# Type rows in two PSUM banks, and the edge-count table in 32 parts instead of 16, in layer 0 of a relational graph network

## The chip, the core and the metric

The kernel runs on one core of one Trainium2 chip. The metric is the device time of one execution in microseconds. Beside it stands a hardware profile of one execution: for each engine when each instruction began, how long it took, and what ended the wait ahead of it. TensorE is PE in the profile (PEld for its weight loads), VectorE is DVE, ScalarE is ACT, GpSimd is POOL and SyncE is SP. A q behind a name (DVEq) means the engine's queue, where register arithmetic, branches and table loads run between the engine's own operations.

## What is computed

3125 nodes with 256 features, 50,000 edges sorted by destination, each edge with a source and one of four types. A first small product and a LayerNorm come ahead; then four relational layers, each followed by LayerNorm, ELU and a residual; then a last residual and LayerNorm.

```python
def _rgcn_layer(X, W, root, bias, gamma, beta, src, dst, etype, inv_deg):
    h = jnp.einsum('ni,rio->rno', X, W)
    msg = h[etype, src] * inv_deg[:, None]
    agg = jax.ops.segment_sum(msg, dst, num_segments=X.shape[0])
    out = agg + X @ root + bias
    ...
    out = jax.nn.elu(out)
    return out + X
...
cnt = cnt.at[dst, edge_type].add(1.0)
inv_deg = 1.0 / jnp.maximum(cnt[dst, edge_type], 1.0)
for l in range(DEPTH):
    X = _rgcn_layer(X, weights[l], roots[l], biases[l], ln_gamma[l], ln_beta[l], src, dst, edge_type, inv_deg)
```

The change lies in the first of the four layers (layer 0).

## The kernel before, in words

Nodes stand in 25 tiles of 128 (NT = 25). Edges stand in chunks of 128, and four chunks make a group (J = 4). For each tile the kernel walks the groups whose edges end in the tile: 21 in tile 0, because the destinations are crowded at low numbers, then 9, 7, 6, 6, 5, 5, 5, and 4 or 3 from tile 8 on; 123 in all. Rows of messages are fetched by GpSimd (`gathers`, line 452), one indirect DMA per chunk of 128 edges, into a ring of 36 slots. A gather waits until the group that used its slot has been summed.

In layer 0 the weight of an edge (1 over the count of its destination and type) isn't known yet as a column. For each group TensorE runs one matmul (`select`, line 679) that writes a row of weights for each of the four chunks into the PSUM bank `rowb`: the type rows. VectorE then runs four operations (`find`, line 1389), one per chunk, which compare the destinations with the tile's node numbers, multiply by the type row, and write the matrix S; their sums also give the weight column (line 1395). TensorE then runs `four` (line 670): S times the fetched rows, added into the tile's accumulator. Since there is one bank `rowb`, `select` for the next group waits on `S_ready` until all four finds of the group before have read the bank. The groups of a tile between its first and its last run in a hardware loop; S has eight slots, but inside the loop the same four are used each time, so the find of chunk j also waits until `four` has used chunk j of the group before.

Layers 1 to 3 treat the edges into tile 0 in another way: by a table of counts from (source, type) to the 128 nodes of tile 0. Layer 0 builds this table. It is cut into windows of 8 destination nodes (WD = 8, 16 windows), and window w is built at the end of tile w (`windows_after`, tiles 0 to 15). For each chunk with edges into the window (a visit) VectorE makes two comparison matrices, `hot_key` of 128x800 (line 1316) and `hot_src` of 128x128 (line 1318), and TensorE multiplies them in two matmuls of 400 columns into the two banks of `pw` (line 634). There are two buffers for the matrices (VB = 2). ScalarE then copies the window out (line 812), and every two windows go to DRAM. Ahead of each window VectorE and TensorE each read three numbers from a table in SBUF (line 264): first chunk, end, and offset.

Order on each engine is the order of the program. At the end of tile t TensorE runs the last `four`, the product for the messages of tile t-2 (line 598), and the window; VectorE runs the last finds, LayerNorm and ELU of tile t-1 (`layer_norm_elu`, lines 1257 to 1445), the window, and then the finds of the first group of tile t+1. TensorE begins tile t+1 with `root_product` (line 659).

Of the kernel before, what the change touches and what calls it, by code (L numbers as in the profile page):

```python
# [8 lines left out]
ALU = mybir.AluOpType  # L9
ACT = mybir.ActivationFunctionType  # L10
AX = mybir.AxisListType

P = 128
N = 3125
D = 256
E = 50000
L = 4
R = 4
NT = -(-N // P)
NP = NT * P  # L20
J = 4
# [6 lines left out]
FIRST = 20  # L28
DT = 1
DN = DT * P  # L30
WD = 8
NW = DN // WD
TRC = NT * R
WQ = 2
VB = 2
WINDOWS = tuple(range(17))
PAIRS = -(-NT // 2)
ORDER = (*range(1, PAIRS + 2), 0, *range(PAIRS + 2, NT))
PLACE = tuple(ORDER.index(t) for t in range(NT))
# [17 lines left out]
ROW = P // J  # L57
# [17 lines left out]
def program(nc, x, src, dst, etype, eweight, weights, roots, biases, gammas, betas, out):  # L75
# [11 lines left out]
    with ctx:  # L87
# [15 lines left out]
        typ_rows = typ_rows_f.bitcast(BF16)  # L103
# [6 lines left out]
        stage = spare[:, 0:TRC * WD * WQ].rearrange("p (t d r) -> p t d r", t=NT, r=R)  # L110
# [123 lines left out]
        hp = [pb(f"hp{i}") for i in range(2)]  # L234
        rowb = pb("rowb")
        pw = ctx.enter_context(nc.psum_tensor("pw", [P, KH, 512], F32))
        dense = pw[:, 1, 0:DT * D]
        half_win = WD * TRC // 2
        cnt_ps = acc[0:NH, 0:P]

# [220 lines left out]
        def _(pe):  # L462
# [2 lines left out]
            pe.sem_inc(s["w_src_hot"], J)  # L465
            pe.sem_inc(s["w_mm"], 1)
            pe.sem_inc(s["cnt_mm"], 2)
            pe.sem_inc(s["S_ready"], 1)
            pe.sem_inc(s["inv_add"], 1 + J)
            pe.sem_inc(s["visit_mm"], VB)  # L470
            pe.wait_ge(s["made"], 1)
# [150 lines left out]
            def edge_pairs(w):  # L622

                first, end, off = window_visits(pe, w)
                if w > 0:
                    pe.wait_ge(s["win_out"], w)
                for k in range(2):
                    nc.tensor.matmul(pw[:, k, 0:half_win], zeros[:, 0:P], zeros[:, 0:1].to_broadcast([P, half_win]), start=True, stop=True)
                with pe.Fori(first, end) as c:
                    n = c + off  # L630
                    pe.wait_ge(s["hot_edges"], n + 1)
                    pe.sem_inc(s["passed"], 1)
                    for k in range(2):
                        m = nc.tensor.matmul(pw[:, k, 0:half_win], hot_src[:, bass.ds(n % VB, 1), :].rearrange("p b n -> p (b n)"),  # L634
                                             hot_key[:, bass.ds(n % VB, 1), k * half_win:(k + 1) * half_win].rearrange("p b n -> p (b n)"),
                                             start=False, stop=True, skip_group_check=True)
                    m.then_inc(s["visit_mm"], 1)
                nc.tensor.matmul(pw[:, 1, 0:1], zeros[:, 0:P], zeros[:, 0:1], start=False, stop=True, skip_group_check=True).then_inc(s["win_mm"], 1)

            pe.wait_ge(s["y_ready"], NT)  # L640
            nc.tensor.matmul(cnt_ps, zeros[:, 0:NH], zeros[:, 0:P], start=True, stop=True)
# [23 lines left out]
            def four(t, c, at, v, landed_at):  # L665

                for j in range(J):
                    pe.wait_ge(s["S_ready"], v + (j + 2))
                    pe.wait_ge(s["tiles_landed"], landed_at + (SLOTS + j + 1))
                    nc.tensor.matmul(accs[t % 2][:, 0:D], S[:, at * J + j, :],  # L670
                                     ring[:, bass.ds((c + j) % SLOTS, 1), :].rearrange("p a d -> p (a d)"),
                                     start=False, stop=True, skip_group_check=True).then_inc(s["agg_mm"], 1)

            def select(t, c, v):

                pe.wait_ge(s["sel_ready"], t + 1)
                pe.wait_ge(s["S_ready"], v + 1)
                pe.sem_inc(s["passed"], 1)
                nc.tensor.matmul(rowb[:], typ_rows[:, bass.ds(c * ROW, P)], inv_sel[:, t % 2, :, :].rearrange("p j n -> p (j n)"),  # L679
                                 start=True, stop=True).then_inc(s["t_sel"], J)  # L680

            def dense_start(l):
# [99 lines left out]
        def _(act):  # L782
# [21 lines left out]
            def window_out(w):  # L804

                at, q = w % WQ * WD, w // WQ
                if at == 0 and q > 0:
                    act.wait_ge(s["adj_saved"], q * 16)
                act.wait_ge(s["win_mm"], w + 1)
                for k in range(2):  # L810
                    d = at + k * WD // 2
                    m = nc.scalar.activation(stage[:, :, d:d + WD // 2, :].rearrange("p t d r -> p d t r"),
                                             pw[:, k, 0:half_win].rearrange("p (d t r) -> p d t r", d=WD // 2, r=R), ACT.Copy)
                m.then_inc(s["win_out"], 1)
                if w % WQ == WQ - 1:
                    act.wait_ge(s["win_out"], w + 1)
                    act.dma_start(adj_rows.rearrange("t p (q n) -> q p t n", q=NW // WQ)[q],
                                  stage.rearrange("p t d r -> p t (d r)")).then_inc(s["adj_saved"], 16)
# [149 lines left out]
        def _(dve):  # L968
# [411 lines left out]
            def find(t, c, w, at, back):  # L1380

                for j in range(J):
                    if back:
                        dve.wait_ge(s["agg_mm"], w + (j + 1 + BIAS - back * J))
                    if j == 0:
# [1 line left out]
                        dve.wait_ge(s["t_sel"], w + J)  # L1387
                        dve.sem_inc(s["passed"], 1)
                    v.scalar_tensor_tensor(out=S[:, at * J + j, :], in0=iota[:, t * P:(t + 1) * P], scalar=dst_c[:, bass.ds(c + j, 1)],  # L1389
                                           in1=rowb[:, j * P:(j + 1) * P], op0=ALU.is_equal, op1=ALU.mult,  # L1390
                                           accum_out=found[:, bass.ds(w % (2 * J) + j, 1)]).then_inc(s["S_ready"], 1)
                dve.wait_ge(s["S_ready"], w + (J + 1))
                dve.wait_ge(s["inv_add"], w + (J + 1))
                dve.sem_inc(s["passed"], 1)
                v.tensor_tensor(inv_c[:, bass.ds(c, J)], inv_c[:, bass.ds(c, J)], found[:, bass.ds(w % (2 * J), J)], ALU.add).then_inc(s["inv_add"], J)
# [161 lines left out]
```

## Time and profile before

| what | value |
|---|---|
| time, median of 3 runs (lowest to highest) | 2408.01 us (2398.38 to 2409.26) |
| the profiled execution's own time | 2411.19 us |
| its span | 2409.5 us |
| layer 0, first `root_product` to the last tile's end | about 354 to 1010 us of the span |
| DVE busy over the span | 1334.3 us (55%) |
| PE busy over the span | 1875.5 us (78%) |
| POOL busy over the span | 1396.2 us (58%) |

No engine is busy all the time, so the share of busy time says little here; what counts is which wait ends last in each stretch of layer 0. Times in the profile are microseconds from the start of the span, unless marked ns.

### The profile page before, as it was taken

What the parts mean: (1) busy time and instruction counts of PE and PEld (TensorE: products, weight loads), DVE (VectorE), ACT (ScalarE), POOL (GpSimd) and SP (SyncE); (2) the same over time, 40 slices, a digit from 0 to 9 for tenths busy, and PEclk for the clock granted to TensorE, in tenths of its full rate; (3) what the DMA queues carried; (4) which work ended last, traced back from release to release, by engine and by line L of the source; (5) the groups of instructions that cost most, each with busy time, mean ns of one, the idle gap of its engine ahead of it and who ended that gap; (6) DMA issues with size and microseconds to landing.
All of it is one profiled execution on the core that took longest, in us unless ns stands there. A gap on an engine that the chain in (4) does not pass through costs nothing.

```text
span 2409.5 us, 41670 instructions
## 1 busy us (share of the span) xinstructions
PE 1875.5 (78%) x6754; PEld 1228.8 (51%) x6755; DVE 1334.3 (55%) x4858; ACT 237.9 (10%) x480; POOL 1396.2 (58%) x1511
## 2 busy tenths in 40 slices
PE   3479967777787788868889996788999947778764
PEld 2245544333444445535667663456775625567543
DVE  6683363454555556614456673345566615467776
ACT  2003200000011111100001111000111200000000
POOL 4300047665554546267777774777777567777772
PEclk9589969688888989967899998789999969898888
DMA  5002243233333333445556554455654454455332
GB/s 155 0 1 96 96 140 102 85 105 110 108 104 101 117 101 118 119 155 161 169 182 230 158 154 127 152 171 175 221 189 149 132 195 152 150 177 192 112 118 58
DMA packets 143833, 321.47 MB, mean 133 GB/s; under 512 B 55401, under 2 KB 66779, under 8 KB 143378
## 3 DMA queue, kind: packets, MB, share of 16 engines
q0 software_dynamic: 65664, 179.39, 26.1%
q10 hardware_dynamic: 67046, 128.78, 14.8%
q1 hardware_dynamic: 10972, 11.51, 1.6%
q8 instruction: 66, 1.08, 0.2%
q14 instruction: 85, 0.70, 0.1%
HBM read 253.64 MB, written 65.94 MB: 133 GB/s over the span
## 4 chain that ended last, share of the span: by engine, by line
PE 46%; issue 14%; DVE 14%; POOL 10%; DMA 7%; DVEq 5%; POOLq 1%; ACT 1%; ACTq 0%; SPq 0%
PE acc L670 21%; PE hp L598 11%; POOL space L452 9%; DMA space<-h_rows,idx_now 7%; PE acc L659 3%; PE pw L696 3%; PE pw L634 3%; DVEq L264 2%; PE rowb L679 2%; PE acc L619 2%; DVE S L1389 2%; DVE S L1285 1%; DVE small L1234 1%; DVE S L1402 1%; DVE small L1238 1%
## 5 line engine op out<-in xcount | busy, mean ns | idle before, releaser
L452 POOL DMA_INDIRECT space<-h_rows,idx_now x1368 | 1330.3, 972 | 612.2 <-issue 390.9
L670 PE MATMUL acc<-space,S 128*128 x3432 | 953.8, 425 | 193.1 <-SPq L340 154.6
L670 PEld LDWEIGHTS acc<-space,S 128*128 128x128 f32 x3432 | 674.0, 209 | 418.8 <-issue 321.0
L1402 DVE TENSOR_SCALAR S<-iota,ecol 128x128 f32<-128x128 f32 x1224 | 378.2, 366 | 520.3 <-PE acc L670 409.5
L598 PE MATMUL hp<-held,XT 128*128 128x512 f32 (+1 forms) x800 | 372.5, 609 | 4.7 <-ACT XT L789 4.7
L1389 DVE SCALAR_TENSOR_TENSOR S<-iota,ecol,rowb 128x128 f32<-128x128 f32 x492 | 153.7, 347 | 180.8 <-PE acc L670 164.3
L598 PEld LDWEIGHTS hp<-held,XT 128*128 128x128 f32 x800 | 154.4, 197 | 161.7 <-issue 154.6
L428 POOL COPY idx_now<-idx 128x20 int32 x76 | 19.6, 258 | 298.1 <-DMA h_rows<-hst 297.8
L659 PE MATMUL acc<-held,XT 128*128 128x256 f32 (+1 forms) x388 | 127.5, 460 | 53.9 <-issue 53.9
L800 ACT ACTIVATE hst<-hp 128x512 f32<-128x512 f32 x200 | 119.4, 597 | 482.9 <-PE hp L598 477.6
L659 PEld LDWEIGHTS acc<-held,XT 128*128 128x128 f32 x388 | 83.3, 226 | 101.6 <-issue 92.3
L634 PE MATMUL pw<-space,work 128*128 x192 | 72.9, 478 | 64.1 <-DVE work L1318 55.9
L889 ACT ACTIVATE work<-work 128x256 f32<-128x256 f32 x100 | 41.7, 417 | 819.7 <-DVE work L1441 817.8
L679 PE MATMUL rowb<-inv_sel,held 128*128 128x512 bf16 x123 | 51.8, 422 | 90.1 <-DVE S L1389 71.2
L1285 DVE TENSOR_TENSOR S<-inv_sel,work 128x400 bf16<-128x400 bf16 x196 | 65.8, 392 | 87.2 <-PE acc L619 86.7
L1316 DVE TENSOR_SCALAR space<-space,ecol 128x800 f16 x96 | 45.0, 469 | 77.1 <-issue 45.1
L789 ACT ACTIVATE XT<-tr 128x256 f32<-128x256 f32 x100 | 38.4, 384 | 485.5 <-PE tr L587 475.7
L696 PE MATMUL pw<-space 128*128 128x256 f32 x312 | 81.8, 407 | 0.0
L679 PEld LDWEIGHTS rowb<-inv_sel,held 128*128 x123 | 12.0, 98 | 130.7 <-issue 129.1
L696 PEld LDWEIGHTS pw<-space 128*128 128x128 f32 x312 | 77.3, 327 | 2.4
L634 PEld LDWEIGHTS pw<-space,work 128*128 x192 | 19.5, 102 | 114.4 <-issue 111.7
L696 PE MATMUL pw<-inv_rows,space 128*128 128x256 f32 x288 | 73.4, 398 | 0.0
(329 smaller groups left out, 1330.4 us busy)
## 6 DMA issues: line engine op xcount, KB each, us to landing
h_rows<-hst ACTq DMA_DIRECT2D x100, 512.0 KB, 3.2
space<-h_rows,idx_now POOLq DMA_INDIRECT x1368, 2.8
space<-h_rows ACTq DMA_DIRECT2D x39, 512.0 KB, 4.3
space<-adj_rows ACTq DMA_DIRECT2D x75, 256.0 KB, 4.8
inv_rows<-h_rows ACTq DMA_DIRECT2D x36, 512.0 KB
adj_rows<-space ACTq DMA_DIRECT2D x8, 800.0 KB
x_rows<-X ACTq DMA_DIRECT2D x1, 3200.0 KB, 10.2
held<-x_rows ACTq DMA_DIRECT2D x1, 3200.0 KB, 13.1
```

What stands on the lines that cost most here:

```text
L264: return eng.value_load(tab[0:1, bass.ds(col, 1)], min_val=lo, max_val=hi)
L452: pool.indirect_dma_start(ring[:, k, :], None, h_gather, bass.IndirectOffsetOnAxis(ap=idx_now[:, k:k + 1], axis=0)).then_inc(landed[k], 16)
L598: m = nc.tensor.matmul(hp[b][:], XT[:, k, columns_of(t)], rhs, start=k == 0, stop=k == KH - 1)
L634: m = nc.tensor.matmul(pw[:, k, 0:half_win], hot_src[:, bass.ds(n % VB, 1), :].rearrange("p b n -> p (b n)"), hot_key[:, bass.ds(n % VB, 1 ...
L659: nc.tensor.matmul(accs[t % 2][:, 0:D], XT[:, k, columns_of(t)], wts[:, bass.ds(l, 1), k, R * D:NB].rearrange("p a c -> p (a c)"), start=k ...
L670: nc.tensor.matmul(accs[t % 2][:, 0:D], S[:, at * J + j, :], ring[:, bass.ds((c + j) % SLOTS, 1), :].rearrange("p a d -> p (a d)"), start= ...
L679: nc.tensor.matmul(rowb[:], typ_rows[:, bass.ds(c * ROW, P)], inv_sel[:, t % 2, :, :].rearrange("p j n -> p (j n)"), start=True, stop=True ...
L696: m = nc.tensor.matmul(dense, of[:, :, r], h_back[t % 2][:, r * D:(r + 1) * D], start=False, stop=True, skip_group_check=True)
L800: nc.scalar.activation(hst[:, half, b * 512:(b + 1) * 512], hp[b][:], ACT.Copy).then_inc(s["h_out"], 1)
L1285: return v.tensor_tensor(out_ap, iota_j[:, 0:n, :], place[:, g, c, :].unsqueeze(1).to_broadcast([P, n, J]), ALU.is_equal)
L1389: v.scalar_tensor_tensor(out=S[:, at * J + j, :], in0=iota[:, t * P:(t + 1) * P], scalar=dst_c[:, bass.ds(c + j, 1)], in1=rowb[:, j * P:(j ...
L1402: v.tensor_scalar(S[:, at * J + j, :], iota[:, t * P:(t + 1) * P], dst_c[:, bass.ds(c + j, 1)], inv_c[:, bass.ds(c + j, 1)], ALU.is_equal, ...
```

## The change

- The type rows go alternately into the two banks of `pw`; which one is computed from the position of the group (`v & J`). `select` now waits for the finds of the group before the one before.
- The table is built in 32 windows of 4 nodes (WD = 4), in the one bank `rowb`. A visit is one comparison of 128x400, one of 128x128, and one matmul of 400 columns. There are four buffers (VB = 4), and four windows make one transfer to DRAM (WQ = 4).
- Windows 0 to 7 stand at the end of tiles 0 to 7, one each; windows 8 to 31 stand in pairs at the end of tiles 8 to 19.
- The accumulator `dense` of layers 1 to 3 moves from `pw` to `rowb`.

```diff
-WD = 8
+WD = 4
-WQ = 2
-VB = 2
-WINDOWS = tuple(range(17))
+WQ = 4
+VB = 4
+WINDOWS = (*range(9), *range(10, 33, 2))
...
-        dense = pw[:, 1, 0:DT * D]
-        half_win = WD * TRC // 2
+        dense = rowb[:, 0:DT * D]
+        window = rowb[:, 0:WD * TRC]
+        type_rows = pw[:].rearrange("p k n -> p (k n)")
...
-            pe.sem_inc(s["S_ready"], 1)
+            pe.sem_inc(s["S_ready"], 1 + J)
...
-                    for k in range(2):
-                        m = nc.tensor.matmul(pw[:, k, 0:half_win], hot_src[:, bass.ds(n % VB, 1), :].rearrange("p b n -> p (b n)"),
-                                             hot_key[:, bass.ds(n % VB, 1), k * half_win:(k + 1) * half_win].rearrange("p b n -> p (b n)"),
-                                             start=False, stop=True, skip_group_check=True)
-                    m.then_inc(s["visit_mm"], 1)
+                    nc.tensor.matmul(window, hot_src[:, bass.ds(n % VB, 1), :].rearrange("p b n -> p (b n)"),
+                                     hot_key[:, bass.ds(n % VB, 1), :].rearrange("p b n -> p (b n)"),
+                                     start=False, stop=True, skip_group_check=True).then_inc(s["visit_mm"], 1)
...
-                    pe.wait_ge(s["S_ready"], v + (j + 2))
+                    pe.wait_ge(s["S_ready"], v + (J + j + 2))
...
-                nc.tensor.matmul(rowb[:], typ_rows[:, bass.ds(c * ROW, P)], inv_sel[:, t % 2, :, :].rearrange("p j n -> p (j n)"),
+                nc.tensor.matmul(type_rows[:, bass.ds((v & J) * P, J * P)], typ_rows[:, bass.ds(c * ROW, P)], inv_sel[:, t % 2, :, :].rearrange("p j n -> p (j n)"),
...
-                                           in1=rowb[:, j * P:(j + 1) * P], op0=ALU.is_equal, op1=ALU.mult,
+                                           in1=type_rows[:, bass.ds((w & J) * P + j * P, P)], op0=ALU.is_equal, op1=ALU.mult,
```

```order
L1386 REGISTER_ALU
L1387 REGISTER_ALU
L1389 ISA
L1389 SCALAR_TENSOR_TENSOR S,found<-iota,ecol,rowb 128x128
L1384 REGISTER_ALU
L1389 ISA
L1389 SCALAR_TENSOR_TENSOR S,found<-iota,ecol,rowb 128x128
```

The same place now:

```order
L1381 REGISTER_ALU
L1382 REGISTER_ALU
L1384 ISA
L1384 REGISTER_ALU
L1384 ISA
L1384 SCALAR_TENSOR_TENSOR S,found<-iota,ecol,pw 128x128
L1379 REGISTER_ALU
L1384 ISA x2
L1384 SCALAR_TENSOR_TENSOR S,found<-iota,ecol,pw 128x128
```

Each find now has one more instruction on the queue, since the place of its type row in `pw` is computed, and the first of a group has two more.

TensorE, the window at the end of a tile from 8 to 15, before (`zeros` clears the banks, the loop of visits follows, and a one-column matmul marks the end):

```order
L628 MATMUL pw<-zeros 128x400 x2
L629 UNCONDITIONAL_BRANCH
L629 ISA
L634 ISA x2
L634 MATMUL pw<-space,work 128x400
L634 ISA
L634 MATMUL pw<-space,work 128x400
L629 REGISTER_ALU
L629 COMPARE_AND_BRANCH
L638 MATMUL pw<-zeros 128x1
```

What now stands between the end of the first window of such a tile and the visits of the second:

```order
L636 MATMUL rowb<-zeros 128x1
L265 TENSOR_LOAD tab
L265 ISA x2
L265 TENSOR_LOAD tab
L265 ISA x2
L265 TENSOR_LOAD tab
L265 ISA x2
L628 MATMUL rowb<-zeros 128x400
L629 UNCONDITIONAL_BRANCH
L629 ISA
L633 ISA x2
L633 MATMUL rowb<-space,work 128x400
```

A visit has one matmul in place of two, and a second window brings its own three reads of the table.

VectorE at the end of tile 16, before (the last operation of `layer_norm_elu`, then the first find of tile 17):

```order
L1442 SCALAR_TENSOR_TENSOR work<-work,X 128x256
L1445 SCALAR_TENSOR_TENSOR X<-work 128x256
L1384 ISA
L1386 REGISTER_ALU
L1387 REGISTER_ALU
L1389 ISA
L1389 SCALAR_TENSOR_TENSOR S,found<-iota,ecol,rowb 128x128
```

The same place now:

```order
L1440 SCALAR_TENSOR_TENSOR X<-work 128x256
L265 TENSOR_LOAD tab
L265 ISA x2
L265 TENSOR_LOAD tab
L265 ISA x2
L265 TENSOR_LOAD tab
L265 ISA x2
L1307 UNCONDITIONAL_BRANCH
L1307 ISA
L1311 ISA x2
L1311 TENSOR_SCALAR space<-space,ecol 128x400
```

Tiles 16 to 19 now have two windows each ahead of the next tile's finds, where there were none.

## Rows read from the trace of the kernel before

**Rows 1.** Chain that ended last, 354 to 1010 us: shares by engine and line.

```profile
by line: PE acc L670 22.7%; issue 20.9%; PE pw L634 9.6%; PE rowb L679 5.7%; DVE S L1389 5.7%; PE acc L659 5.1%; DVEq L264 4.3%; DVEq L1389 2.5%; PE hp L598 2.1%; DVE small L1234 2.0%; POOL space L452 1.9%; DMA space<-h_rows,idx_now 1.7%; D
```

**Rows 2.** Stretches of layer 0: length, busy us (instructions) per engine, granted clock, DMA.

```profile
704.00:891.00 187.00, 145.67 (x487) 83.66 (x485) 100.14 (x468) 22.95 (x48) 89.98 (x98) 0.87 0.35 105
891.00:1010.00 119.00, 102.84 (x362) 64.88 (x360) 74.69 (x371) 16.53 (x34) 54.56 (x58) 0.95 0.37 105
```

**Rows 3.** Waits in layer 0: who waited for whom, us in total, times, longest.

```profile
POOL space L452 <- PE acc L670: 180.0, 72, 10.5
...
PE rowb L679 <- DVE S L1389: 70.4, 70, 2.4
```

**Rows 4.** Timeline, one loop turn of tile 1: start, us, engine, line, [idle before <-releaser].

```profile
475.85 0.39 PE L679 MATMUL rowb<-inv_sel,held 128*128 128x512 bf16 x1 [0.85 <-DVE S L1389]
...
476.22 1.99 PE L670 MATMUL acc<-space,S 128*128 x8
...
477.41 0.35 DVE L1389 SCALAR_TENSOR_TENSOR S<-iota,ecol,rowb 128x128 f32<-128x128 f32 x1 [1.41 <-PE acc L670]
...
477.70 0.35 DVE L1389 SCALAR_TENSOR_TENSOR S<-iota,ecol,rowb 128x128 f32<-128x128 f32 x1
...
478.39 0.35 DVE L1389 SCALAR_TENSOR_TENSOR S<-iota,ecol,rowb 128x128 f32<-128x128 f32 x1
...
479.03 0.17 DVE L1395 TENSOR_TENSOR ecol<-ecol,found  x1 [0.28 <-DVE S L1389]
...
479.06 0.39 PE L679 MATMUL rowb<-inv_sel,held 128*128 128x512 bf16 x1 [0.86 <-DVE S L1389]
```

**Rows 5.** Chain pieces, tile 17, finds of the loop's turn: start, us, what.

```profile
909.85 0.04 DVEq L1386
...
910.13 0.14 DVEq L1389
...
910.32 0.10 DVE S L1389
```

**Rows 6.** Chain pieces ahead of the first visit after tile 8: start, us, what.

```profile
723.06 0.15 DVEq L1316
...
723.25 0.06 DVEq L1316
```

**Rows 7.** Line 264 in layer 0, VectorE's queue: ns min/median/max, first and last start.

```profile
L264 DVEq TENSOR_LOAD <-tab x120: 298/304/1100, 356.8 to 994.4; - x120
L264 DVEq FUSED_REGOPS  x120: 183/190/190, 357.2 to 994.7; - x120
```

**Rows 8.** Timeline of VectorE, the first visits after tile 8.

```profile
723.37 0.43 DVE L1316 TENSOR_SCALAR space<-space,ecol 128x800 f16 x1 [2.08 <-issue]
723.71 0.26 DVE L1318 TENSOR_SCALAR work<-space,work 128x128 f16 x1
724.41 0.43 DVE L1316 TENSOR_SCALAR space<-space,ecol 128x800 f16 x1 [0.44 <-issue]
```

**Rows 9.** Line 634 in the windows of tiles 0 and 7: ns, first and last start.

```profile
L634 PE MATMUL pw<-space,work x40: 510/525/541, 442.9 to 466.6; 128*128 x40
...
L634 PE MATMUL pw<-space,work x10: 332/341/541, 699.4 to 703.9; 128*128 x10
```

**Rows 10.** Timeline of PE: `root_product` at the start of tiles 14 to 17.

```profile
846.81 2.06 PE L659 MATMUL acc<-held,XT 128*128 128x256 f32 x4
...
868.99 2.06 PE L659 MATMUL acc<-held,XT 128*128 128x256 f32 x4
...
891.36 2.06 PE L659 MATMUL acc<-held,XT 128*128 128x256 f32 x4
...
906.17 1.03 PE L659 MATMUL acc<-held,XT 128*128 128x256 f32 x4
```

**Rows 11.** Timeline of POOL: gathers around the start of tile 1.

```profile
471.69 0.94 POOL L452 DMA_INDIRECT space<-h_rows,idx_now  x1 [8.54 <-PE acc L670]
472.94 0.95 POOL L452 DMA_INDIRECT space<-h_rows,idx_now  x1 [0.30 <-issue]
```

More of the change, by code:

```diff
@@ L626, in edge_pairs @@
                     pe.wait_ge(s["win_out"], w)
-                for k in range(2):
-                    nc.tensor.matmul(pw[:, k, 0:half_win], zeros[:, 0:P], zeros[:, 0:1].to_broadcast([P, half_win]), start=True, stop=True)
+                nc.tensor.matmul(window, zeros[:, 0:P], zeros[:, 0:1].to_broadcast([P, WD * TRC]), start=True, stop=True)
                 with pe.Fori(first, end) as c:
@@ L632, in edge_pairs @@
                     pe.sem_inc(s["passed"], 1)
-                    for k in range(2):
-                        m = nc.tensor.matmul(pw[:, k, 0:half_win], hot_src[:, bass.ds(n % VB, 1), :].rearrange("p b n -> p (b n)"),
-                                             hot_key[:, bass.ds(n % VB, 1), k * half_win:(k + 1) * half_win].rearrange("p b n -> p (b n)"),
-                                             start=False, stop=True, skip_group_check=True)
-                    m.then_inc(s["visit_mm"], 1)
-                nc.tensor.matmul(pw[:, 1, 0:1], zeros[:, 0:P], zeros[:, 0:1], start=False, stop=True, skip_group_check=True).then_inc(s["win_mm"], 1)
+                    nc.tensor.matmul(window, hot_src[:, bass.ds(n % VB, 1), :].rearrange("p b n -> p (b n)"),
+                                     hot_key[:, bass.ds(n % VB, 1), :].rearrange("p b n -> p (b n)"),
+                                     start=False, stop=True, skip_group_check=True).then_inc(s["visit_mm"], 1)
+                nc.tensor.matmul(window[:, 0:1], zeros[:, 0:P], zeros[:, 0:1], start=False, stop=True, skip_group_check=True).then_inc(s["win_mm"], 1)
             pe.wait_ge(s["y_ready"], NT)
@@ L809, in window_out @@
                 act.wait_ge(s["win_mm"], w + 1)
[L810 to L814, printed above, removed]
+                nc.scalar.activation(stage[:, :, at:at + WD, :].rearrange("p t d r -> p d t r"),
+                                     window.rearrange("p (d t r) -> p d t r", d=WD, r=R), ACT.Copy).then_inc(s["win_out"], 1)
                 if w % WQ == WQ - 1:
@@ L1389, in find @@
                     v.scalar_tensor_tensor(out=S[:, at * J + j, :], in0=iota[:, t * P:(t + 1) * P], scalar=dst_c[:, bass.ds(c + j, 1)],
-                                           in1=rowb[:, j * P:(j + 1) * P], op0=ALU.is_equal, op1=ALU.mult,
+                                           in1=type_rows[:, bass.ds((w & J) * P + j * P, P)], op0=ALU.is_equal, op1=ALU.mult,
                                            accum_out=found[:, bass.ds(w % (2 * J) + j, 1)]).then_inc(s["S_ready"], 1)
-                dve.wait_ge(s["S_ready"], w + (J + 1))
+                dve.wait_ge(s["S_ready"], w + (2 * J + 1))
                 dve.wait_ge(s["inv_add"], w + (J + 1))
```

## The prediction

> **What bounds the kernel now.** Everything that changes in weight lies in layer 0, so I read that stretch alone. First the chain that ended last, 354 to 1010 us [rows 1]: `four` (L670) has 22.7% of it, the window's matmuls (L634) 9.6%, `select` (L679) and the finds (L1389) 5.7% each, the table reads on VectorE's queue (L264) 4.3%. A fifth is "issue": engines busy with queue work. So the chain goes back and forth between TensorE and VectorE, and no engine alone sets the end. Then the stretches [rows 2]: PE is busy 145.67 of 187 us in tiles 8 to 15 and 102.84 of 119 us from tile 16 on, so both engines have gaps. The waits [rows 3] show what the change aims at: `select` waits 70.4 us, in 70 places, for the finds of the group before. The timeline of one loop turn gives the pattern [rows 4]: `select` waits 0.86 and takes 0.39, `four` takes 1.99, and the next `select` stands 3.21 after the last. One thing more: GpSimd's gathers wait 180.0 us for `four` to free a slot [rows 3], so mostly they are ahead. In tile 0 they are not: a gather takes 1.25 from start to start [rows 11], 5.0 per group of four, so once the ring is used up a turn of 3.21 is hidden behind them.
>
> **The change part by part.** The visits of each window are counted from the sorted destinations (a chunk is a visit where it has edges into the window); before, they agree with the matmuls of the trace, two for each visit: 40 in window 0, so 20 visits, and 10 in window 7, so 5 [rows 9].
>
> 1. *The price of a visit.* In window 0 a visit took 23.7/19, about 1.23 us, in window 7 about 1.06 [rows 9]: two matmuls of 510 to 541 ns while TensorE has its low clock, so TensorE sets the pace. After tile 8 VectorE's two comparisons start 0.34 apart and the next visit starts at 1.04 [rows 8]: the operations fill 0.68 and the queue (arithmetic for the addresses, branch) the rest. With one matmul per visit VectorE sets the pace everywhere, and I take 1.04. Half the width leaves the queue's part as it is; I take nothing off for it, and a rival below does.
>
> 2. *Window 0, tiles 1 to 7.* Window 0 has 15 visits in place of 20: 24.6 becomes 15.6, **-9.0**. Tiles 1 to 7 have 33 in place of 45: 45 by 1.14 (the mean of the two ends) is 51.3, 33 by 1.04 is 34.3, **-17.0**. Behind the last visit TensorE has one matmul less, 0.42 between 341 and 525 ns [rows 9], in eight tiles **-3.4**.
>
> 3. *Tiles 8 to 15.* Both windows of a tile stand where one stood. Visits go from 31 to 46, since a chunk that spans two small windows is visited twice: 31 by 1.11 is 34.4, 46 by 1.04 is 47.8. Each second window also has its own three table reads, on both engines side by side: three times a load (304 ns) and fused arithmetic (190 ns) [rows 7] with the gaps between them, about 1.85. Eight make 14.8. Less eight times 0.42: **+24.8**.
>
> 4. *Tiles 16 to 19.* They had no window. What one costs on the path is seen in two neighbours of three groups each [rows 10]: tile 14, with a window of four visits, lasts 22.18 from `root_product` to `root_product`, tile 16 without one 14.81. The difference, 7.4, holds everything: reads, four visits, and the low clock behind them (`root_product` takes 2.06 after a window and 1.03 without; the granted clock is 0.87 of full in tiles 8 to 15 and 0.95 from 16 on [rows 2]). A pair has 4.5 visits on average: 7.4 + 1.85 + 0.5 by 1.04 - 0.42 is 9.4, four times **+37.5**. So the change adds 96 to 112 visits and 16 to 32 windows.
>
> 5. *The loop of groups.* With two banks `select` no longer waits, and PE alone could turn in 0.39 + 1.99 = 2.38. VectorE then becomes late: four finds 0.29 apart are 0.87, from the last find to the add 0.64 [rows 4], from the add to the next find 0.17 for the add, 0.47 from L1386 to the find [rows 5], and some 0.21 between (my estimate, as in before the wait hides it): together 2.36. The order of VectorE now shows one queue instruction more for each find, and another for the first of a group. No row has it alone. The nearest is the visit, whose two register instructions put its first operation 0.31 behind the first of them [rows 6, 8], where the find's single one takes 0.19 [rows 5]: 0.12, in other pairs 0.10; I take 0.11, and 0.09 for the arithmetic. That is 4 by 0.11 + 0.09 = 0.53, a turn of 2.88, a gain of 0.33. Tiles 1 to 24 have 54 groups inside loops: **-18**. Tile 0 gets nothing, as the gathers hold it. The bounds: hidden altogether, the instruction leaves PE's 2.38, a gain of 0.83 or 44 us; at 0.15 each (the longest ISA row, [rows 6]) the gain is 0.17 or 9.
>
> 6. *The finds outside the loop.* First and last groups pay too: 0.53 and about 0.3 (the second part overlaps `four`), 0.83 in each of 24 tiles, between 0 and 20; as the first finds of a tile stand on the chain between window and `four`, I take 60%, **+12**.
>
> The pages of the Trainium skill speak to this instruction. "Perfetto Trace Analysis", section "Sequencer-only Instruction (DRAIN, etc)", says that the profile reports only the execution of such an instruction, not its fetch and decode. The rows agree: 0.06 long, yet 0.12 later. By row lengths alone the find would cost 0.06 to 0.09 and the loop would gain 5 to 10 us more.
>
> 7. *At nothing.* The transfer of four windows instead of two, ScalarE's copy of a window, `zeros` (one matmul for two), and `dense` in another bank of layers 1 to 3: all lie beside the next tile's work or replace an equal. Four buffers in place of two cannot help a loop that VectorE paces. If the copy out were not done when the second window of a pair wants the bank, it would cost about 0.5 in each of twelve tiles, 6 us; the three table reads (1.85) cover it.
>
> The sum: -9.0 - 17.0 - 3.4 + 24.8 + 37.5 - 18 + 12 = +27. On the profiled execution's 2411.2 that is 2438; the median lies 3.2 lower, so **2435**.
>
> **Rivals.** *PE becomes the bound* (the other side): the extra instructions run while the finds wait anyway, and a turn is 2.38. Terms 1 to 4 come to +33, the loop gives 44, term 6 nothing: -11; some 6 of it the gathers take in tiles 1 to 3. 2403, no slower. It decides from a turn of 2.60 (then 54 by 0.61 pays the +33). For it: the idle of VectorE in each turn, 1.41 [rows 4]. Against: that idle is the wait that the change removes. *The gathers bind in the first tiles*: at the start of tile 1 GpSimd idles 8.54 [rows 11], and terms 1 and 2 want 9 there; about 10 are taken back, 2445. *Width sets a visit*: from 800 to 128 columns the comparison falls from 0.43 to 0.26 [rows 8], so 400 would take 0.32; if that shows, 112 visits save 0.11 each, 12 us, 2423. The page "VectorE: DVE Perf Modes", section "The perf-mode tier table", supports it with 693 ns for 2048 elements of 16-bit data, so a cost by the elements; the row's slope fits the direction, but the time between operations is not in it. *The windows of tiles 16 to 19 hide* behind TensorE: term 4 falls away, 2397; against it is tile 14. *`select` waits as before*, since VectorE's own order keeps a turn at 3.21 or more: no gain, term 6 in full, 2461. By a plain reading of [rows 3] the whole 70.4 us would go; that would be a time under 2400, but the wait is spent in turns that VectorE ends.
>
> **How the numbers follow.** Chances: the forecast 0.57 (its own range 2418 to 2450, from the loop's and term 6's bounds: 2397 with both ends low to 2458 with both high, and less likely at either end), PE bound 0.12, gathers 0.12, width 0.06, hidden windows 0.05, `select` waiting 0.08. The range 2403 to 2456 leaves out half of the second and most of the last two, under 2 in 10. About 0.5%, 12 us, is what a measurement of this kernel can tell from no change: 2396 to 2420. Faster comes from the hidden windows and the low end of PE bound, 0.05; the same from the rest of these, half of the width case and a little of the forecast, 0.19; slower 0.76.
>
> **What would show it.** In the new profile: a loop turn from `select` to `select` near 2.88 (2.38 would be the rival, 3.21 the wait unchanged); visits 1.04 apart on VectorE, or 0.93; tiles 16 to 18 lasting about 24 each, where tile 16 lasted 14.81; a second window that starts its visits about 1.85 after the first ends; tile 1's gathers idle for less than 8.54. It is wrong if queue instructions overlap the finds, if the low clock follows a single matmul less often than a pair, or if the second window's reads run beneath the first.

## The result, and the profile after

The changed kernel takes 2463.32 us (median of 4 runs, 2462.08 to 2472.1), the kernel before 2407.02 in the same comparison: a ratio of 1.0249, 95% interval 1.0214 to 1.0284. The forecast was 2435, 2403 to 2456. The sign was right; the loss is about twice the forecast (+56 where +27 stood), and outside the range. The profiled execution's span grew from 2409.5 to 2462.6, by 53.1.

All of it lies in layer 0. Here is the time from one `root_product` to the next, summed by stretches, for the kernel before, the changed one, and the first experiment (32 windows, but one bank for the type rows), which splits the change in two:

| tiles | before | one bank, 32 windows | after | windows: forecast | windows: measured | banks: measured |
|---|---|---|---|---|---|---|
| 0 | 112.3 | 102.0 | 102.9 | -9.4 | -10.3 | +0.9 |
| 1 to 7 | 237.4 | 217.1 | 219.4 | -20.0 | -20.3 | +2.4 |
| 8 to 15 | 187.0 | 217.8 | 223.8 | +24.8 | +30.8 | +6.0 |
| 16 to 19 | 59.5 | 93.9 | 98.8 | +37.5 | +34.4 | +4.9 |
| 20 to 24 | 81.6 | 83.4 | 86.1 | 0 | +1.8 | +2.6 |
| sum | 677.7 | 714.1 | 730.9 | +32.9 | +36.4 | +16.8 (forecast -6) |

The window terms hold in their sum. The banks were to give 6 us back and cost 17. Experiments 6 and 8 below, equal in time, differ by 4.3 us in such a sum over layer 0, so a difference of a few us in one row of the table tells little.

The stretches of the changed kernel (tile 0, tiles 1 to 7, 8 to 15, 16 to 19; columns as in [rows 2]):

```profile
356.80:459.80 103.00, 75.08 (x212) 35.30 (x211) 45.16 (x230) 0.00 (x0) 71.85 (x79) 0.81 0.33 94
459.80:679.20 219.40, 155.19 (x517) 94.28 (x530) 118.33 (x565) 15.23 (x32) 143.61 (x158) 0.87 0.37 109
679.20:903.00 223.80, 151.25 (x472) 85.84 (x478) 108.58 (x499) 22.88 (x48) 90.34 (x98) 0.80 0.30 88
903.00:1001.70 98.70, 68.23 (x210) 39.62 (x212) 47.81 (x218) 11.55 (x24) 35.16 (x38) 0.79 0.29 87
```

In tiles 16 to 19 the granted clock was 0.96 of full speed in the kernel before (0.95 in the longer stretch of [rows 2]) and is 0.79 now. Each of these tiles now ends with windows (in the 7 us ahead of tile 17 TensorE was busy for 2.1), and during the `root_product` at the start of tile 17 the granted clock is 0.50, the level of 1.2 GHz, where it was 1.00 before. Timeline of PE, start of tiles 16 and 17 [rows 10]:

```profile
902.97 2.06 PE L657 MATMUL acc<-held,XT 128*128 128x256 f32 x4
927.16 2.06 PE L657 MATMUL acc<-held,XT 128*128 128x256 f32 x4
```

Tile 16 lasts 24.19 where it lasted 14.81: 9.4 more, as much as was worked out for a pair of windows. But with one bank (first experiment) it lasts 22.60, which is 7.8 more; the other 1.6 came with the banks. The pair itself, on VectorE's timeline (start, duration, operation, idle before):

```profile
918.43 0.42 DVE L1440 SCALAR_TENSOR_TENSOR X<-work 128x256 f32<-128x256 f32 x1 [0.22 <-ACT work L884]
920.90 0.32 DVE L1311 TENSOR_SCALAR space<-space,ecol 128x400 f16 x1 [2.04 <-issue]
921.15 0.25 DVE L1313 TENSOR_SCALAR work<-space,work 128x128 f16 x1
921.93 0.33 DVE L1311 TENSOR_SCALAR space<-space,ecol 128x400 f16 x1 [0.53 <-issue]
...
924.79 0.32 DVE L1311 TENSOR_SCALAR space<-space,ecol 128x400 f16 x1 [2.35 <-issue]
```

A visit comes 1.03 after the last, though its first operation takes 0.32 instead of 0.43 [rows 8]; a second window's visits start 2.86 after the start of the first window's last visit, which is a visit and 1.83 for the table reads.

One turn of the loop in tile 1 [rows 4], first and second find, add, first find of the next group:

```profile
470.54 0.35 DVE L1384 SCALAR_TENSOR_TENSOR S<-iota,ecol,pw 128x128 f32<-128x128 f32 x1 [0.88 <-PE acc L668]
...
470.93 0.35 DVE L1384 SCALAR_TENSOR_TENSOR S<-iota,ecol,pw 128x128 f32<-128x128 f32 x1
...
472.38 0.16 DVE L1390 TENSOR_TENSOR ecol<-ecol,found  x1 [0.33 <-DVE S L1384]
...
473.42 0.35 DVE L1384 SCALAR_TENSOR_TENSOR S<-iota,ecol,pw 128x128 f32<-128x128 f32 x1 [0.88 <-PE acc L668]
```

The finds stand 0.39 apart instead of 0.29, and the turn is 2.88, as forecast. The rows name `four` (L668) as what ended VectorE's idle 0.88, but in that time VectorE's queue runs nine instructions of its own, from the add to the next find, and it is `four` that waits, 0.89 in each of these turns, for the first find:

```profile
474.06 1.99 PE L668 MATMUL acc<-space,S 128*128 x8 [0.89 <-DVE S L1384]
```

So VectorE sets the turn. In tile 4 it is 3.12, because the third find comes 0.52 behind the second, and the way back to the loop's begin (add to find) takes 1.14 instead of 1.04:

```profile
576.29 0.35 DVE L1384 SCALAR_TENSOR_TENSOR S<-iota,ecol,pw 128x128 f32<-128x128 f32 x1 [1.04 <-PE acc L668]
...
576.68 0.35 DVE L1384 SCALAR_TENSOR_TENSOR S<-iota,ecol,pw 128x128 f32<-128x128 f32 x1
...
577.20 0.35 DVE L1384 SCALAR_TENSOR_TENSOR S<-iota,ecol,pw 128x128 f32<-128x128 f32 x1 [0.16 <-issue]
...
578.27 0.18 DVE L1390 TENSOR_TENSOR ecol<-ecol,found  x1 [0.33 <-DVE S L1384]
...
579.41 0.35 DVE L1384 SCALAR_TENSOR_TENSOR S<-iota,ecol,pw 128x128 f32<-128x128 f32 x1 [0.96 <-PE acc L668]
```

The wait that the change aimed at is much shorter. The finds' line of the changed kernel in layer 0 (name, count, ns min/median/max; below it who waited for the finds, us and times):

```profile
L1384 DVEq FUSED_REGOPS  x976: 57/85/150, 357.2 to 1065.4; - x196
...
L1384 DVEq ALU_OP  x122: 45/45/50, 357.4 to 1064.2; - x122
...
  PE acc L668: 22.8, 37
  PE pw L677: 11.1, 15
```

The 11.1 can't be set beside the 70.4 of [rows 3] as it stands: of the changed kernel's 123 `select` matmuls the profile has only 93 (those of tile 1's loop are among the missing), of the kernel before all. The weight loads ahead of them were all recorded. For the 54 `select` of the loops in tiles 1 to 24, the time from the end of the matmul before to the weight load adds up to 57.0 us before, 53.2 with one bank and 18.1 now. So the wait did go, and layer 0 became longer all the same. With one bank the finds' line has half the register instructions (the same 30 `select` are missing there, so that 51.9 and 11.1 do compare):

```profile
L1384 DVEq FUSED_REGOPS  x492: 93/93/146, 354.5 to 1047.4; - x164
...
  PE pw L677: 51.9, 55
```

At the start of tile 1 GpSimd's longest idle is 1.66 instead of 8.54 [rows 11], with gathers now close to the pace there:

```profile
465.41 0.94 POOL L453 DMA_INDIRECT space<-h_rows,idx_now  x1 [0.30 <-PE acc L668]
...
473.23 0.98 POOL L453 DMA_INDIRECT space<-h_rows,idx_now  x1 [1.66 <-PE acc L668]
```

### The profile page after: what moved, and what is told of

It reads as the page before. It is cut to its first block, busy times and chain, and to the rows that moved or that the text cites. A ratio compares the mean times of both kernels' runs of the same rounds, so it can differ in the third digit from the quotient of the medians.

```text
span 2462.6 us, 43072 instructions
## 1 busy us (share of the span) xinstructions
PE 1868.2 (76%) x6658; PEld 1235.6 (50%) x6691; DVE 1346.8 (55%) x4890; ACT 237.1 (10%) x480; POOL 1388.8 (56%) x1511
## 4 chain that ended last, share of the span: by engine, by line
PE 41%; issue 16%; DVE 14%; POOL 10%; DVEq 8%; DMA 6%; POOLq 1%; ACT 1%; ACTq 0%; SPq 0%
PE acc L668 19%; PE hp L599 10%; POOL space L453 10%; DMA space<-h_rows,idx_now 6%; PE rowb L694 3%; PE acc L657 3%; DVEq L265 3%; DVE S L1384 2%; DVEq L1384 2%; PE acc L620 2%; DVE S L1280 1%; DVE small L1229 1%; POOLq L265 1%; DVE small L1233 1%; DVEq L1311 1%
## 5 line engine op out<-in xcount | busy, mean ns | idle before, releaser
L668 PE MATMUL acc<-space,S 128*128 x3432 | 965.2, 430 | 236.6 <-SPq L341 174.5
L668 PEld LDWEIGHTS acc<-space,S 128*128 128x128 f32 x3432 | 685.1, 212 | 448.0 <-issue 345.0
L1384 DVE SCALAR_TENSOR_TENSOR S<-iota,ecol,pw 128x128 f32<-128x128 f32 x492 | 167.0, 347 | 181.2 <-PE acc L668 129.3
L633 PE MATMUL rowb<-space,work 128*128 x112 | 53.1, 474 | 104.1 <-DVE work L1313 95.0
L1311 DVE TENSOR_SCALAR space<-space,ecol 128x400 f16 x112 | 37.5, 335 | 112.3 <-issue 98.0
L633 PEld LDWEIGHTS rowb<-space,work 128*128 x112 | 11.4, 102 | 150.6 <-issue 150.6
L694 PE MATMUL rowb<-space 128*128 128x256 f32 x312 | 81.0, 404 | 0.0
L694 PEld LDWEIGHTS rowb<-space 128*128 128x128 f32 x312 | 77.0, 327 | 2.2
L694 PE MATMUL rowb<-inv_rows,space 128*128 128x256 f32 x288 | 73.4, 398 | 0.0
L1229 DVE SCALAR_TENSOR_TENSOR small<-small 128x1 f32<-128x1 f32 x300 | 66.6, 222 | 11.2 <-DVE small L1226 0.7
L694 PEld LDWEIGHTS rowb<-inv_rows,space 128*128 128x128 f32 x288 | 71.0, 331 | 0.1
## 6 DMA issues: line engine op xcount, KB each, us to landing
x_rows<-X ACTq DMA_DIRECT2D x1, 3200.0 KB, 10.3
```

Of the source, the lines that this page charges most:

```text
L633: nc.tensor.matmul(window, hot_src[:, bass.ds(n % VB, 1), :].rearrange("p b n -> p (b n)"), hot_key[:, bass.ds(n % VB, 1), :].rearrange("p ...
L668: nc.tensor.matmul(accs[t % 2][:, 0:D], S[:, at * J + j, :], ring[:, bass.ds((c + j) % SLOTS, 1), :].rearrange("p a d -> p (a d)"), start= ...
L694: m = nc.tensor.matmul(dense, of[:, :, r], h_back[t % 2][:, r * D:(r + 1) * D], start=False, stop=True, skip_group_check=True)
L1229: v.scalar_tensor_tensor(out=rsv[k][:], in0=rs[k][:], scalar=rs[k][:], in1=vhalf[:], op0=ALU.mult, op1=ALU.mult).then_inc(sem, 1)
```

## The experiments

**1. The windows alone.** The changed kernel with the type rows in one bank.

```diff
...
-type_rows[:, bass.ds((v & J) * P, J * P)]
+type_rows[:, 0:J * P]
...
-in1=type_rows[:, bass.ds((w & J) * P + j * P, P)]
+in1=type_rows[:, j * P:(j + 1) * P]
...
```

The waits on `S_ready` go back to those of the kernel before.

> The changed kernel (2463.3 us) with one bank for the type rows: the 32 windows and their places stay, the computed place of the type row and with it the added instructions on VectorE's queue go, and the wait of select for the finds of the group before is back. Theory A (VectorE's own order, finds, table reads, LayerNorm, window, sets the end of the short tiles, so that every added queue instruction is paid in full and the banks gain only in loops of long tiles): the first and last groups of 24 tiles get back 48 by about 0.6 = 29 us, the 54 loop groups lose about 0.2 each, 11 us: 2445 us. Theory of the prediction (loop -18, added instructions +12): about 2469 us. Tiles 20 to 24, which have no window, come back to their length before (12.2 to 15.4 us) by A.

Measured: 1.0187 of the kernel before (1.0159 to 1.0215), against 1.0249 with the banks. The time, 2454 us, lies between the two that were expected, 2445 and 2469. The banks as written cost 0.6%; the two intervals just touch, but in layer 0 of the traces the cost is 16.8 us, with every stretch longer. The prediction's terms 5 and 6 had them as a gain of 6.

**2. The banks without their queue work.** A find had two computed places, its column of destinations and its slot in `found`; the change adds a third, the type row. Here `found` gets a fixed place.

```diff
-accum_out=found[:, bass.ds(w % (2 * J) + j, 1)]
+accum_out=found[:, j:j + 1]
...
-dve.wait_ge(s["inv_add"], w + 1)
+dve.wait_ge(s["inv_add"], w + (J + 1))
...
```

> The changed kernel with found at a fixed place (the add of the group before is waited for instead of that of two groups before), so that a find in two banks has as many queue instructions as before the change, but for two at a group's first find. Theory A: the loop turn falls from 2.88 to 3.12 us to about 2.5, 54 by 0.4 = 21 us less, and first and last groups get 48 by 0.4 = 19 us back: about 2423 us. Theory of the prediction: 54 by 0.4 and 60% of 19: about 2430 us. If the gathers set the pace of the first tiles, or queue work lies under waits: 2455 us or more.

Measured: 1.0082 (1.0055 to 1.0110), 2431 us: near the two lower times expected (2423 and 2430), which it doesn't tell apart. That is 1.7% below the changed kernel by the ratios, and 33 us less in layer 0 of the traces. Tiles 1 to 7 take 204.1 in place of 219.4, tiles 8 to 15 213.6 in place of 223.8. A turn in tile 1, first and second find, add, next find:

```profile
468.68 0.35 DVE L1384 SCALAR_TENSOR_TENSOR S<-iota,ecol,pw 128x128 f32<-128x128 f32 x1 [0.81 <-PE acc L668]
...
468.98 0.35 DVE L1384 SCALAR_TENSOR_TENSOR S<-iota,ecol,pw 128x128 f32<-128x128 f32 x1
...
470.19 0.17 DVE L1390 TENSOR_TENSOR ecol<-ecol,found 128x4 f32 x1 [0.28 <-DVE S L1384]
...
471.16 0.35 DVE L1384 SCALAR_TENSOR_TENSOR S<-iota,ecol,pw 128x128 f32<-128x128 f32 x1 [0.80 <-PE acc L668]
```

The turn is 2.48, close to the 2.38 estimated for TensorE alone. So with one computed place fewer the second bank does bring something, and as written its queue instructions cost more than that. (Fixing `found` alone gives 8 to 9 us with one bank too, as run 7 shows.)

**3. Another place for the windows.** `WINDOWS = tuple(range(0, 33, 2))`: pairs at tiles 0 to 15, none in 16 to 19.

> The changed kernel with the 32 windows in pairs at the end of tiles 0 to 15, where the 16 windows were before, and none in tiles 16 to 19. The visits and the table reads stay as many. If a window costs the path its reads and visits wherever it stands, the four tiles save only what a tile's first window brings beyond its visits (a low TensorE clock behind it, 1.03 us, and half-hidden starts): 4 by 1 to 3 us, 2451 to 2459 us. If tiles 16 to 19 are the dear place, as VectorE is late there and nothing hides a window, and in tiles 0 to 7 a second window lies beside TensorE's product: 2430 us or less. Tiles 16 to 19 return to 14 to 18 us each in both.

Measured: 1.0240 (1.0215 to 1.0266), as the changed kernel. Tiles 16 to 19 fall to 63.2. Tiles 0 to 7 rise by 42.4 from the changed kernel's; they have 25 more visits and eight second windows, which at 1.04 and 1.83 is about 41. Tiles 8 to 15 have seven visits fewer and take 8.6 less. A window costs its reads and visits wherever it stands; not even the few us of the first expectation were saved.

**4. The queue work alone.** The kernel before, with a computed place that is the same place, for three of the four finds of a group.

```diff
-in1=rowb[:, j * P:(j + 1) * P]
+in1=rowb[:, bass.ds((w & 1) * P + j * P, P)] if j < J - 1 else rowb[:, j * P:(j + 1) * P]
```

> The kernel before (2407 us) with four added queue instructions for each group of finds (the type row's place is computed, but is the same place), nothing else. Theory A: first and last groups pay 48 by 0.4 = 19 us; in the loop the finds stand on the chain select, finds, select, so that the turn grows by 0.2 to 0.4 of 3.21, 11 to 22 us: 2437 to 2449 us. If waits hide queue work (VectorE idles 1.41 us in each turn): 2407 to 2415 us.

Measured: 1.0109 (1.0083 to 1.0135), 26 us more and 2438 us, within the first expectation. The turn in tile 1 is 3.52, where it was 3.21:

```profile
480.60 0.35 DVE L1389 SCALAR_TENSOR_TENSOR S<-iota,ecol,rowb 128x128 f32<-128x128 f32 x1 [1.61 <-PE acc L670]
...
480.99 0.35 DVE L1389 SCALAR_TENSOR_TENSOR S<-iota,ecol,rowb 128x128 f32<-128x128 f32 x1
...
484.12 0.35 DVE L1389 SCALAR_TENSOR_TENSOR S<-iota,ecol,rowb 128x128 f32<-128x128 f32 x1 [1.66 <-PE acc L670]
```

VectorE idles 1.61 in this turn, and the added instructions still lengthen it: what matters is that they stand between the first find and the last, on which `select` waits.

**5, 6 and 7. The banks on the kernel before.** The 16 windows stay; a tile's first type row stays in `rowb`, the others go to `pw` in turn, and `select` waits until ScalarE has copied the window out of `pw`. In 6 `found` is fixed as well, in 7 it is fixed with one bank and no other change.

```diff
...
+                    if t > 0 and len(windows_after(t - 1)):
+                        pe.wait_ge(s["win_out"], windows_after(t - 1)[-1] + 1)
                     select(t, lo_t + J, w_t + lo_t + J)
...
```

> The kernel before with its 16 windows of 8 nodes, and of the change only the banks: the type rows of a tile's first group stay in rowb, those of its other groups go to the two banks of pw in turn by a computed place (with the added queue instructions). Theory A (added queue work is paid in full outside the loops): last groups 24 by 0.6 = 14 us more, loops 54 by 0.2 = 11 us less: about 3 us above the kernel before, within 0.5% of it. Theory of the prediction (loops 0.33 less each, first and last groups 60%): 10 to 14 us below it.

> The same with found at a fixed place, so that a find has one computed place fewer. Theory A: the loop turn is about 2.5 us instead of 3.21, 54 by 0.7 = 38 us at most; the gathers hold back what they held in the run with found fixed and 32 windows, where the banks gave 17 to 25 us: 12 to 25 us below the kernel before. If the gain there came only from the fixed place and not from the banks, the next kernel but one has the same gain.

> The kernel before with found at a fixed place and nothing else: one register instruction per group fewer ahead of the add. By both theories 0 to 6 us below the kernel before (48 groups by 0.09 = 4, and select in the loop waits for the finds, not for the add).

Measured: 5: 1.0080 (1.0052 to 1.0108); 6: 0.9998 (0.9985 to 1.0011); 7: 0.9963 (0.9949 to 0.9977), 9 us below the kernel before, above the 0 to 6 expected. The fifth run missed both expectations. The sixth was expected 12 to 25 us below the kernel before, but is no faster, and slower than the seventh, which has one bank: here the banks bring nothing even without their queue work. The trace of 6 shows what stands in the way. TensorE's three table reads for the next tile stand behind the wait on the copy, and the loop's first `select` behind the reads. Reads in tile 8, kernel before and run 6 (tile 8 begins at 704.3 and at 699.3; ns min/median/max, first and last start):

```profile
L264 PEldq TENSOR_LOAD <-tab x3: 882/898/962, 706.5 to 709.1; - x3
```

```profile
L265 PEldq TENSOR_LOAD <-tab x3: 300/828/962, 702.6 to 705.3; - x3
```

They begin 2.2 after `root_product` before, and 3.3 in run 6. The loop's first turn in that tile is 5.24 there, where the kernel before has 3.83 (first finds of two groups):

```profile
703.67 0.35 DVE L1392 SCALAR_TENSOR_TENSOR S<-iota,ecol,pw 128x128 f32<-128x128 f32 x1 [3.44 <-PE acc L671]
...
708.91 0.35 DVE L1392 SCALAR_TENSOR_TENSOR S<-iota,ecol,pw 128x128 f32<-128x128 f32 x1 [3.16 <-PE acc L671]
```

TensorE's queue runs ahead of its matmuls here, so a wait in it moves the reads back. That agrees with the Trainium skill, "Advanced Engine Details and Errata", section "Sequencer Loop": engine instructions are read ahead into a queue while control work goes on. In the kernel before, the reads in tile 8 do begin at 706.5, ahead of the first `four` at 707.06, and go on while it runs. All turns of tiles 1 to 24 fit this: they take 3.32 on average in run 6, 2.78 in run 2, which has two banks and no wait on a copy, and 2.76 in run 12 below, where the reads stand elsewhere.

**8. Fewer waits.** Run 6 with one wait in place of four at a tile's first group.

> The sixth run's kernel (two banks, found fixed) in which the first group of a tile waits once for the four products of the group two before, where each of its finds waited for one: three register instructions fewer in each of 25 tiles. Theory A (VectorE's queue work at a tile's begin is on the path): 24 by 0.27 = 6 us below the sixth run; if waits hide it: no difference.

Measured: 1.0000 (0.9987 to 1.0013): no difference from run 6. Theory A's claim that all queue work at a tile's begin is on the path is not borne out in this kernel, where TensorE's reads come later than the first finds.

**9, 10 and 11. The reads at a tile's begin.** TensorE's reads for tile t + 1 move ahead of tile t's wait for LayerNorm: in run 6's kernel (9), in run 7's with one bank (10), in run 2's (11).

> The sixth run's kernel (16 windows, two banks in turn, found fixed; 2409.8 us, 0.9998 of the kernel before) with TensorE's three table reads for the next tile moved from behind the first four of a tile to its begin, ahead of the wait for LayerNorm and root_product. If what stands between the first group and the loop is TensorE's own reads (0.8 to 0.96 us each while matmuls are queued), the banks' gain now shows: the loop's first turn falls from 3.4 to 5.2 us towards 2.6 to 3.2, 20 tiles by about 1, 15 to 20 us less: 2390 to 2395 us. If VectorE's reads or the finds are what is late there: 2405 to 2412 us. If the reads at the tile's begin are on the path themselves: 24 by 1.5 = up to 36 us more.

> The seventh run's kernel (16 windows, one bank, found fixed; 2402.3 us) with the same move of TensorE's reads. With one bank the select behind the reads waits for VectorE's finds (3.2 us turns), so the reads lie under that wait in part: 0 to 10 us less, 2392 to 2402 us. If this kernel is as fast as the ninth, the banks bring nothing of their own even with their costs taken away; if the ninth is faster by over 8 us, they do.

> The changed kernel with found fixed (second run, 1.0082 of the kernel before) and the same move of TensorE's reads. By the first reading above: 10 to 20 us less, 0.2 to 0.9% above to level with the kernel before; if the 32 windows alone still cost their 35 us of reads and visits, it stays above the ninth run by 25 to 40 us.

Measured: 9: 1.0048 (1.0034 to 1.0062); 10: 1.0119 (1.0103 to 1.0134); 11: 1.0223 (1.0206 to 1.0240). All three are slower than the kernels they start from (6, 7 and 2), against what was expected first: at a tile's begin the reads themselves are on the path. In run 10 the tiles 1 to 15, which end with a window, take 31.2 us more than in run 7, and tiles 16 to 24 take 2.2 less. But 9 against 10, where the reads stand alike, has the two banks 0.7% ahead.

**12 and 13. The reads ahead of the window.** The same reads one tile earlier, behind the messages and ahead of the window, where TensorE waits for VectorE's LayerNorm; in run 6's kernel (12) and run 7's (13).

```diff
...
                     if t > 1:
                         messages(t - 2, True)
+                    if t + 2 < NT:
+                        ahead = tile_visits(pe, t + 2)
                     for w in windows_after(t):
...
```

> The ninth run's kernel (16 windows, two banks, found fixed) with TensorE's table reads a tile earlier: behind the messages of a tile and ahead of its window, where TensorE waits for VectorE's LayerNorm. In the tenth run the reads at a tile's begin cost the one-bank kernel 34 us in layer 0, 32 of them in the 16 tiles with a window; the same reads ahead of the window should lie under the wait for VectorE. Then the banks' gain of about 17 us (ninth run against tenth) is left with no cost for the reads: 2388 to 2398 us, 12 to 22 below the kernel before. If the reads push the window's own reads and visits back, they cost there too: 2410 to 2422 us.

> The seventh run's kernel (16 windows, one bank, found fixed; 0.9963 of the kernel before) with TensorE's table reads ahead of the window, as in the twelfth run. If the banks are what the twelfth run gained (the reads only stood in their way), one bank gains nothing by the move: 0.995 to 0.999 of the kernel before, 8 to 17 us above the twelfth run. If the moved reads are the gain, whatever the banks: 0.990 to 0.993.

Measured: 12: 0.9921 (0.9899 to 0.9944), 2392.39 us, 20 us below the kernel before in that comparison and the fastest version; 13: 0.9977 (0.9963 to 0.9992). Both lie within what was expected. The intervals stand apart: the move gains nothing with one bank (run 7 had 0.9963), and with the reads out of the way two banks are 0.56%, 13 us, ahead of one. In tile 8 of run 12 the first turn is now 3.04:

```profile
698.20 0.35 DVE L1393 SCALAR_TENSOR_TENSOR S<-iota,ecol,pw 128x128 f32<-128x128 f32 x1 [3.38 <-PE acc L671]
...
701.24 0.35 DVE L1393 SCALAR_TENSOR_TENSOR S<-iota,ecol,pw 128x128 f32<-128x128 f32 x1 [0.83 <-PE acc L671]
```

**14. The same on the changed kernel** with `found` fixed.

> The changed kernel with found fixed (1.0082 of the kernel before) and TensorE's table reads ahead of the windows. If the price of 32 windows is the 35 us of the first run in layer 0 and the rest is as in the twelfth run (20 us below the kernel before): 12 to 18 us above the kernel before, 1.005 to 1.008. If the reads cannot hide ahead of two windows: 1.010 or more.

Measured: 1.0085 (1.0065 to 1.0106), as run 2's 1.0082: the move brings nothing here, where no wait on a copy holds the queue back. It is a little above what was expected. Run 12, with 16 windows, is 1.6% lower; the 32 windows, which cost 36 us in run 1, are the larger part of this, and the kernels differ besides in the first type row of each tile, which run 12 leaves in `rowb`.

## Why the prediction missed

- **What bounds the kernel** (TensorE and VectorE in turn, gathers only in tile 0): borne out. Tile 0 gains from the window and nothing from the loop.
- **Terms 1 to 4, the windows** (+32.9): right in the prices of their parts and in the sum. Run 1 has +36.4. The visit was forecast at 1.04 and took 1.03, a second window 1.85 and 1.83. The sum owes something to luck: tiles 8 to 15 are 6 us dearer than forecast, for which no cause was found, and 16 to 19 are 3 us cheaper (tile 16 alone +7.8 for +9.4). The rival by width falls: the comparison is 0.11 shorter, but the visit is not, since its 1.03 is set by the queue. For the comparison alone the Trainium skill ("VectorE: DVE Perf Modes", "The perf-mode tier table") has 693 ns for 2048 elements of 16-bit data, from which 400 columns less would save about 0.14, an estimate near the 0.11 measured. The rival by hidden windows falls too, as tiles 16 to 19 take 34 us more in run 1.
- **Term 5, the loop** (54 by -0.33 = -18): this step failed, mainly by its count. A tile of n groups has n - 2 of them in the loop, 54 in all, but only n - 3 turns from one to the next, 30; the last loop group is followed by the tile's last group, outside the loop. I measured from the finds' starts, after against run 1. The 30 turns went from 3.35 to 3.15 on average, -6: a gain of 0.20 each where 0.33 was forecast, since only some tiles reach 2.88. Yet from the second group's first find to the last group's, which covers 53 of the 54 steps, the sum over tiles 1 to 23 went from 158.6 to 159.1: the other 23 steps lost the 6 again. There VectorE was not waiting before the change either: its last group followed about 2.42 behind in most tiles, with no idle time ahead of it in 22 of 23 tiles of run 1, because `selector` for the next tile stands there. In the kernel before, end of tile 8:

```profile
714.13 0.39 PE L679 MATMUL rowb<-inv_sel,held 128*128 128x512 bf16 x1 [0.87 <-DVE S L1389]
...
714.30 0.69 DVE L1377 TENSOR_TENSOR inv_sel<-inv_rows,quarter 128x512 bf16<-128x512 bf16 x1
...
714.91 0.34 DVE L1389 SCALAR_TENSOR_TENSOR S<-iota,ecol,rowb 128x128 f32<-128x128 f32 x1
```

  `select` waits 0.87 there, which is part of the 70.4, but its row is written while VectorE is still busy with `selector`. Added queue work was all that these steps got (2.42 became 2.71). So the net of the loop term is zero.
- **Term 6, the finds outside the loop** (60% of 20, +12): mis-sized. By the same starts, in 23 tiles, the first group's finds take 7.6 us more (1.58 to 1.91 on average from first find to add), the stretch to the second group 3.1, the last group 3.8, and what lies between tiles 2.3: 16.8, nearly the full price of 20. That it is paid nearly in full fits VectorE's own chain (finds, table reads, finds, LayerNorm, window) setting the length of the short tiles: tiles 20 to 24, with 3 groups each and no window, have +2.6, and in run 4, with queue work alone, +2.7. It need not hold for every queue instruction: three fewer per tile gained nothing in run 8.
- **The price of a queue instruction** (0.11): right; the finds are 0.10 further apart. The row itself is 0.06 to 0.10 long, so that start to start is the number to take. This agrees with the Trainium skill, "Perfetto Trace Analysis", "Sequencer-only Instruction (DRAIN, etc)", by which the profile leaves out fetch and decode.
- **The rivals.** The sum of "`select` waits as before" (no gain in the loop, term 6 in full: 2461) is what came, but not by its mechanism, as the turn did fall. "PE becomes the bound" would have needed the queue work to hide; runs 2 and 4 show that it doesn't. "The gathers bind": tile 1's idle fell to 1.66, yet tiles 1 to 7 gained the 20 of the window terms in run 1, so the 10 us of this rival were not taken back.
- **Two readings of the prediction.** The upper end "2458 with both high" doesn't follow from its own bounds, 9 us more for the loop and 8 for term 6: that is 2452. And [rows 4] have the fourth find 0.98 behind the first, not 0.87.
- **The median's rest.** Layer 0 has +53.3 in the profiled executions, the medians differ by 56.3; the other 3 lie within the spread of the runs (2398 to 2409 before, 2462 to 2472 after).

What stays open: why a turn is 2.88 in tile 1 and 3.12 in tile 4, with the same instructions; what makes tiles 8 to 15 dearer than forecast; and whether run 6's loss comes wholly from the added wait, as the wait alone was not taken out.

## What to carry to other kernels

Count the steps that a wait governs by the gaps between them, and look at each end of a loop apart: most of the wait of 70.4 us went, but that was worth nothing where the engine waited for was itself late. A buffer chosen at run time cost a queue instruction for each operation that uses it here, and on an engine whose own order sets the stage this was paid nearly in full; free another computed place first. A narrower table cost reads and visits anew for each part, and moving them to other tiles (run 3) did not hide them.

## What was not expected of the hardware

- A register read of the table takes 0.30 us in the middle, but up to 1.03 on VectorE's queue in layer 0 of the changed kernel (ns min/median/max), and 0.88 to 0.96 on TensorE's in tile 8 of the kernel before:

```profile
L265 DVEq TENSOR_LOAD <-tab x168: 297/303/1030, 359.5 to 1050.2; - x168
```

- Finds with the same instructions run at a turn of 2.88 us in tile 1, 2.97 in tile 3 and 3.12 in tile 4.
- Fixing the place of `found` alone (run 7), which takes one register instruction per group away, gave 0.37%, 8 to 9 us, more than the 4 us that it was priced at. The finds' own register instruction also fell from 93 to 57 ns (median), with as many of them.
